# Recurrence state in four buffers, one-hot matrices with the two choices innermost, one bias product a block, and another order at the end of GpSimd's queue

## The chip, the core and the metric

The kernel runs on one core of a Trainium2 chip. The metric is the device time of one execution in microseconds, the median of three runs.

## What is computed

Input x has 32 sequences of 256 tokens with 128 features (8192 tokens). With xn = layernorm(x), the output is x + attention(xn) + experts(xn), all in fp32.

```python
q, k, v = silu(xn @ Wq.T), silu(xn @ Wk.T), silu(xn @ Wv.T)     # 16 heads of 8
f = log_sigmoid(xn @ Wf.T); k = k / max(norm(k), 1e-12)
S = exp(f) * S + k[:, None] * v[None, :]; o = q @ S             # scan over the tokens, per head
o = layernorm(o * sigmoid(xn @ Wg1.T @ Wg2.T)) * ln_w @ Wo.T
...
top_vals, top_idx = top_k(xn @ Wg + bg, 2); w = softmax(top_vals)   # 8 experts, 2 chosen
h = xn @ W0[e] + b0[e]; g = silu(xn @ W1[e] + b1[e])                # hidden size 512
y = (h * g) @ W2[e] + b2[e]; out = sum over the chosen e of w * y
```

## The kernel before

Every engine has its own program, and semaphores tie them; the order on each engine is the order in the code. Tokens go in 16 units of 512 (64 tiles of 128). There are three stages.

**Front** (0 to about 155 us). Rows are normalised, turned, split into high and low parts, and multiplied with the gate's weights; VectorE finds the two chosen experts of each token and a slot for each choice. Slots are sorted by expert in blocks of 512. To build the table slot → token, `one_hots(u)` on VectorE compares an iota with the slot's row and tile numbers (`is_row`, `is_tile`), 2 × 4 pairs of matrices a unit in two buffers; ScalarE's `rows_with_ids` scales `is_row` with the token's number (`row_id`); TensorE multiplies `row_id` and `is_tile` into the table, and between these it makes the keys (`keys_product`) and their sums of squares, while ScalarE runs `key_unit`. `front_over` is the barrier behind this stage.

**Middle.** Step u handles expert blocks 2u and 2u + 1 and unit u of the recurrence. Its 8 sub-steps v are 4 hidden chunks c for each of the two blocks q. TensorE runs `up` (two times three products of 512 columns), at c = 1 `down` of the block before and `turn_slots` of the block after, and the unit's projections. ScalarE applies the gate (`gated`), scales a finished block's rows (`scale_rows`, which signals `y_ready`), and takes the high part of turned rows (`slot_high_part`). VectorE runs in each v: `scan` (the state, two buffers by v), `hide` (the hidden tile), `kv_product`, `query_state`; once a step come `norm_keys` (the key product `k_cur`), `reset_decay`, `gate_o`, `statistics_o`, `means_o` and `inverse_std_o`.

GpSimd issues the indirect DMAs: `gather(b)` reads a block's 512 rows (four DMAs into `slot_rows`), `scatter(b)` adds a block's rows to the output (four DMAs), and `add_attention(u)` adds a unit's attention rows with one DMA. A scatter waits until all scatters before it have landed (`y_out`), since they add into the same rows.

**End.** 36 blocks exist for this input. Step 16 handles blocks 32 and 33 with no unit, and a loop runs once for blocks 34 and 35. On ScalarE, in chunk c = 2 of a block, `slot_high_part` of the next block stands ahead of `scale_rows` of the block before:

```python
                    if c == 2:
                        slot_high_part(b + 1, 1 - q)
                    gate(b, q, c, u)
                    if c == 0:
                        slot_tokens(b + 2, q)
                    if c == 2 and not (first and q == 0):
                        scale_rows(b - 1, 1 - q)
```

## Time and profile before

| | us |
|---|---|
| median of 3 runs (741.68 to 750.70) | 746.49 |
| profiled execution | 747.09 |
| its span, first to last instruction | 745.4 |
| PE busy | 603.3 (81%) |
| DVE (VectorE) busy | 606.9 (81%) |
| ACT (ScalarE) busy | 353.0 (47%) |
| POOL (GpSimd) busy | 453.9 (61%) |
| mean granted TensorE clock | 0.922 |

The busy shares are averages over stages with different limits. For GpSimd, busy is the time of its DMA instructions; it idles about 0.3 us between two of them. The profiled execution took 0.6 us more than the median, and its span is 1.7 us shorter than its time.

### The profile page before, as it was taken

The page shows a single profiled execution, that of the slowest core. Times are in us where ns is not written, and L with a number is a line of the kernel's source. Part 1 is how long each engine was busy: PE and PEld are TensorE (multiplying, and loading weights), DVE is VectorE, ACT ScalarE, POOL GpSimd, SP SyncE. Part 2 cuts the span into 40 slices and gives each one's busy share as a digit, 9 for nine tenths or more (in the row PEclk, how much of TensorE's full clock was granted, in tenths as well). Part 3 has the DMA queues.
Part 4 walks back from the last instruction along what each step waited for, and adds up shares of the span by engine and source line. Part 5 has one row for each costly group of instructions (what it writes and reads, how often), then busy time and mean ns, then how long its engine had stood idle before and what let it go on. Part 6 is the DMA issues. An engine that isn't in the chain of part 4 may idle for free. (4 is left out here: it accounts for less than half of the span.)

```text
span 745.4 us, 12902 instructions
## 1 busy us (share of the span) xinstructions
PE 603.3 (81%) x3363; PEld 449.9 (60%) x3364; DVE 606.9 (81%) x1094; ACT 353.0 (47%) x794; POOL 453.9 (61%) x344
## 2 busy tenths in 40 slices
PE   1568676765899989989889998999899899887940
PEld 0356223334677777877678676777686677666830
DVE  6997888858698989889998998999999899943210
ACT  1224557762334555445644555446545464355320
POOL 0761000042377777777777877777777787686784
PEclk9987879877899999999999999999999999999985
DMA  9898365157869799797997997989979879656633
GB/s 271 292 316 291 115 202 152 43 158 220 275 164 272 191 219 248 175 270 196 221 277 158 272 233 179 275 187 235 267 181 278 212 185 290 129 112 159 142 45 31
DMA packets 102909, 151.55 MB, mean 203 GB/s; under 512 B 16738, under 2 KB 62932, under 8 KB 96980
## 3 DMA queue, kind: packets, MB, share of 16 engines
q1 hardware_dynamic: 64212, 118.45, 51.8%
q0 software_dynamic: 34048, 24.24, 22.6%
q10 hardware_dynamic: 4608, 8.39, 3.1%
q8 instruction: 16, 0.26, 0.1%
q14 instruction: 25, 0.20, 0.1%
HBM read 115.10 MB, written 40.13 MB: 208 GB/s over the span
## 5 line engine op out<-in xcount | busy, mean ns | idle before, releaser
L585 POOL DMA_INDIRECT out_rows<-y_rows,tokens_out x144 | 238.0, 1653 | 85.3 <-issue 38.7
L569 POOL DMA_INDIRECT slot_rows<-xn_dram,tokens_in x152 | 162.8, 1071 | 161.7 <-issue 140.7
L733 ACT ACTIVATE gated<-psum,bias_cur 128x512 f32<-128x512 f32 x144 | 99.1, 688 | 241.7 <-PE psum L1193 231.1
L1086 DVE TENSOR_TENSOR_SCAN state<-decay,psum 128x512 f32<-128x512 f32 x128 | 155.9, 1218 | 10.2 <-DVE decay L1064 2.5
L1341 PE MATMUL psum<-w_cur,hidden 128*128 128x128 f32 x1152 | 159.7, 294 | 0.0
L1341 PEld LDWEIGHTS psum<-w_cur,hidden 128*128 128x128 f32 x1152 | 150.7, 204 | 0.2
L1057 DVE SCALAR_TENSOR_TENSOR hidden<-psum,bias_cur,gated 128x512 f32<-128x512 f32 x144 | 106.1, 737 | 51.1 <-ACT gated L733 43.8
L1191 PE MATMUL psum<-xs_hi,w_cur 128*128 128x512 f32 x288 | 126.7, 440 | 17.3 <-issue 10.4
L1192 PE MATMUL psum<-xs_lo,w_cur 128*128 128x512 f32 x288 | 115.5, 401 | 0.0
L1193 PE MATMUL psum<-xs_hi,w_cur 128*128 128x512 f32 x288 | 115.2, 400 | 0.0
L1191 PEld LDWEIGHTS psum<-xs_hi,w_cur 128*128 128x128 f32 x288 | 55.1, 191 | 65.5 <-issue 44.4
L1077 DVE TENSOR_TENSOR psum<-v_wide,k_cur 128x512 f32<-128x512 f32 x128 | 88.2, 689 | 2.5 <-DMA v_wide<-v_dram 2.4
L1095 DVE TENSOR_TENSOR q_state<-state,q_s 128x512 f32<-128x512 f32 x128 | 87.6, 684 | 0.0
L1339 PE MATMUL psum<-b_cur,pick 128*128 128x128 f32 x144 | 46.0, 320 | 26.3 <-DVE hidden L1057 26.3
L1193 PEld LDWEIGHTS psum<-xs_hi,w_cur 128*128 128x128 f32 x288 | 55.2, 192 | 13.6
L1192 PEld LDWEIGHTS psum<-xs_lo,w_cur 128*128 128x128 f32 x288 | 55.5, 193 | 7.8
L1339 PEld LDWEIGHTS psum<-b_cur,pick 128*128 128x128 f32 x144 | 29.3, 204 | 38.2 <-DVE hidden L1057 20.8
L1191 PE MATMUL psum<-x_hi,proj_hi 128*128 128x512 f32 (+1 forms) x96 | 46.5, 484 | 4.1 <-SPq L473 1.7
L742 ACT ACTIVATE y_rows<-psum,weight_cur 128x128 f32<-128x128 f32 x144 | 40.7, 372 | 5.3 <-PE psum L1341 5.3
L1225 PE MATMUL psum<-ident,xn_all 128*128 128x128 f32 x64 | 15.9, 396 | 32.7 <-DVE xn_all L880 32.7
L1192 PE MATMUL psum<-x_lo,proj_hi 128*128 128x512 f32 (+1 forms) x96 | 42.1, 438 | 0.0
L1193 PE MATMUL psum<-x_hi,proj_lo 128*128 128x512 f32 (+1 forms) x96 | 41.8, 435 | 0.0
(150 smaller groups left out, 798.1 us busy)
## 6 DMA issues: line engine op xcount, KB each, us to landing
w_cur<-w_dram SPq DMA_DIRECT2D x37, 1024.0 KB
v_wide<-v_dram SPq DMA_DIRECT2D x128, 256.0 KB, 5.6
w_cur<-in_w SPq DMA_DIRECT2D x37, 256.0 KB
w_dram<-w_cur SPq DMA_DIRECT2D x8, 1024.0 KB, 4.9
xn_dram<-xn_all SPq DMA_DIRECT2D x16, 272.0 KB, 5.0
xn_all<-in_x SPq DMA_DIRECT2D x16, 256.0 KB, 5.2
w_raw<-in_w SPq DMA_DIRECT2D x16, 256.0 KB, 5.4
out_rows<-in_x SPq DMA_DIRECT2D x8, 512.0 KB, 8.7
```

The costliest lines, as they stand in the source:

```text
L569: pool.indirect_dma_start(slot_rows[:, q, s], None, xn_dram, bass.IndirectOffsetOnAxis(tokens_in[:, q, s:s + 1], 0)).then_inc(rows_in[q], 16)
L585: pool.indirect_dma_start(out, bass.IndirectOffsetOnAxis(tokens_out[:, q, s:s + 1], 0), y_rows[:, q, s], None, compute_op=ALU.add).then_in ...
L733: act.activation(gated[:, c % 2], g_ps[c][:, :], ACT.Silu, bias=bias_cur[:, q, HC + c:HC + c + 1]).then_inc(gated_ready, 1)
L1057: dve.scalar_tensor_tensor(out=hidden[:, q, c], in0=h_ps[c][:, :], scalar=bias_cur[:, q, c:c + 1], in1=gated[:, c % 2], op0=add, op1=mul). ...
L1077: dve.tensor_tensor(kv_ps[:, :], v_wide[:, v], k_cur[:, par], mul).then_inc(kv_ready, 1)
L1086: dve.tensor_tensor_scan(state[:, v % 2], decay[:, par], kv_ps[:, :], 0.0, mul, add).then_inc(state_ready, 1)
L1095: dve.tensor_tensor(q_state[:, v], state[:, v % 2], q_s[:, par], mul).then_inc(qs_ready, 1)
L1191: pe.matmul(out_ps, w_h, x_h, start=True, stop=False)
L1192: pe.matmul(out_ps, w_h, x_l, start=False, stop=False)
L1193: return pe.matmul(out_ps, w_l, x_h, start=False, stop=True)
L1339: pe.matmul(rows_ps, pick2[:], b2_cur[:, q], start=True, stop=False)
L1341: ins = pe.matmul(rows_ps, hidden[:, q, c, P * s:P * s + P], w2_cur[:, q, c], start=False, stop=(c == HC - 1))
```

## The change

- `state` has four buffers by v % 4 where it had two, so that a scan waits for the query product four sub-steps back.
- In VectorE's step, `norm_keys` goes from ahead of the scan of v = 7 to between `statistics_o` and `means_o` of v = 6, and `reset_decay` from the end of v = 7 to behind its scan.
- `is_row`, `is_tile`, `row_id` and the bf16 iota get the two choices as their innermost dimension. TensorE reads them with a stride of two.
- `down` makes one bias product of 512 columns (the bias row read again for each of four groups), where it made four of 128.
- On GpSimd, step 16 no longer gathers block 35, the loop gathers 2j + 1 and 2j + 2 where it gathered 2j + 2 and 2j + 3, and the last attention addition goes from behind the loop to ahead of it, with its wait in the loop.

```diff
-        state = sb("state", [P, 2, UNIT], to=late)
+        state = sb("state", [P, STATES, UNIT], to=late)
...
-                gather(b + 3, 1)
+                if more or not isinstance(u, int) or u < UNITS:
+                    gather(b + 3, 1)
                 scatter(b, 0)
 
             pairs_in_steps(pool, step)
             step(UNITS, 0, UNITS // 2, False, False, False)
             pairs = all_pairs(pool)
+            add_attention(UNITS - 1, 1, 2 * UNITS + 1)
             with pool.Fori(UNITS + 1, pairs) as j:
+                gather(2 * j + 1, 1)
+                attention_added(UNITS - 1)
+                scatter(2 * j - 1, 1)
                 gather(2 * j + 2, 0)
-                scatter(2 * j - 1, 1)
-                gather(2 * j + 3, 1)
                 scatter(2 * j, 0)
             last = last_pair(pool)
-            add_attention(UNITS - 1, 1, 2 * last + 1)
-            attention_added(UNITS - 1)
             scatter(2 * last + 1, 1)
...
-                rows, tiles = (a[:, UT * u:UT * u + UT].rearrange("p t c -> p (t c)").unsqueeze(2)
-                               for a in (row_b, tile_b))
-                dve.tensor_tensor(is_row[:, u % 2], iota_b[:, 0:P].unsqueeze(1).broadcast_to([P, 2 * UT, P]),
-                                  rows.broadcast_to([P, 2 * UT, P]), ALU.is_equal)
+                rows, tiles = (a[:, UT * u:UT * u + UT].unsqueeze(2) for a in (row_b, tile_b))
+                dve.tensor_tensor(is_row[:, u % 2], iota_b[:, 0:P].unsqueeze(1).broadcast_to([P, UT, P, 2]),
+                                  rows.broadcast_to([P, UT, P, 2]), ALU.is_equal)
...
-                wait(dve, qs_ready, at - 1)
+                wait(dve, qs_ready, at - STATES + 1)
...
-                    pe.matmul(real_ps, row_id[:, par, m], is_tile[:, par, m], start=False, stop=False
+                    pe.matmul(real_ps, row_id[:, par, m // 2, :, m % 2], is_tile[:, par, m // 2, :, m % 2], start=False, stop=False
...
+                pe.matmul(y_ps.rearrange("p (s d) -> p s d", s=SUBS), pick2[:],
+                          b2_cur[:, q].unsqueeze(1).broadcast_to([P, SUBS, D]), start=True, stop=False)
                 for s in range(SUBS):
-                    rows_ps = y_ps[:, D * s:D * s + D]
-                    pe.matmul(rows_ps, pick2[:], b2_cur[:, q], start=True, stop=False)
```

GpSimd's queue from the scatter of block 31 on, before (`slot_rows` rows are gathers, `out_rows<-y_rows` rows scatters; the gathers are of blocks 35, 36 and 37):

```order
L585 DMA out_rows<-y_rows,tokens_out 8704x128 x4
L569 DMA slot_rows<-xn_dram,tokens_in 128x136 x4
L585 DMA out_rows<-y_rows,tokens_out 8704x128 x4
...
L569 DMA slot_rows<-xn_dram,tokens_in 128x136 x4
L336 ISA
L585 DMA out_rows<-y_rows,tokens_out 8704x128 x4
...
L569 DMA slot_rows<-xn_dram,tokens_in 128x136 x4
L336 REGISTER_ALU
L585 DMA out_rows<-y_rows,tokens_out 8704x128 x4
...
L593 DMA out_rows<-attn 128x4x128
L580 REGISTER_ALU
L585 DMA out_rows<-y_rows,tokens_out 8704x128 x4
```

The same stretch after:

```order
L586 DMA out_rows<-y_rows,tokens_out 8704x128 x8
L374 TENSOR_LOAD pairs_i
L374 ISA x2
L594 DMA out_rows<-attn 128x4x128
...
L570 DMA slot_rows<-xn_dram,tokens_in 128x136 x4
L337 ISA
L586 DMA out_rows<-y_rows,tokens_out 8704x128 x4
...
L570 DMA slot_rows<-xn_dram,tokens_in 128x136 x4
L337 REGISTER_ALU
L586 DMA out_rows<-y_rows,tokens_out 8704x128 x4
```

Scatters 31 and 32 now stand next to each other, the addition follows them, gathers 35 and 36 have moved to just ahead of scatters 33 and 34, gather 37 is gone, and scatter 35 (the last row of the program, not shown) follows scatter 34 directly.

VectorE from the statistics of v = 6 to the scan of v = 0 of the next step, before (`k_cur` is the key product, `state` the scan, `decay` the resets):

```order
L1110 BN_STATS bn_o<-psum 128x6 x4
L1118 BN_AGGR mv_o<-bn_o 128x2 x4
L1068 ISA
L1069 TENSOR_TENSOR k_cur<-k_cur,inv_cur 128x512
...
L1086 SCALAR_TENSOR_TENSOR state<-decay,psum 128x512
...
L1077 TENSOR_TENSOR psum<-v_wide,k_cur 128x512
L1095 TENSOR_TENSOR q_state<-state,q_s 128x512
L1064 MEMSET decay 128x1 x2
L1083 ISA
```

The same stretch after:

```order
L1112 BN_STATS bn_o<-psum 128x6 x4
L1070 ISA
L1071 TENSOR_TENSOR k_cur<-k_cur,inv_cur 128x512
L1120 BN_AGGR mv_o<-bn_o 128x2 x4
L1086 REGISTER_ALU
L1088 SCALAR_TENSOR_TENSOR state<-decay,psum 128x512
L1064 REGISTER_ALU
L1066 MEMSET decay 128x1 x2
```

The key product stands between statistics and aggregation, and the resets stand behind the scan of v = 7, with four more instructions between them and the scan of v = 0.

## Rows read from the trace of the kernel before

**Rows 1.** Waits from 230 to 655 us: total us, times, longest

```profile
POOL out_rows L585 <- DMA out_rows<-attn: 24.0, 14, 3.6
...
DVE hidden L1057 <- ACT gated L733: 15.5, 26, 1.9
```

**Rows 2.** Timeline of VectorE in one step: start us, us, idle before

```profile
534.01 0.66 DVE L1069 TENSOR_TENSOR k_cur<-k_cur,inv_cur 128x512 f32<-128x512 f32 x1
...
538.50 1.22 DVE L1086 TENSOR_TENSOR_SCAN state<-decay,psum 128x512 f32<-128x512 f32 x1 [0.25 <-DVE decay L1064]
...
544.04 0.70 DVE L1095 TENSOR_TENSOR q_state<-state,q_s 128x512 f32<-128x512 f32 x1
544.84 1.22 DVE L1086 TENSOR_TENSOR_SCAN state<-decay,psum 128x512 f32<-128x512 f32 x1
...
563.17 0.38 DVE L1118 BATCH_NORM_AGGREGATE mv_o<-bn_o 128x2 f32<-128x6 f32 x4 [0.19 <-DVE bn_o L1110]
563.46 0.66 DVE L1069 TENSOR_TENSOR k_cur<-k_cur,inv_cur 128x512 f32<-128x512 f32 x1
```

**Rows 3.** Timeline of GpSimd: first DMA of the scatter of block 2

```profile
231.12 1.62 POOL L585 DMA_INDIRECT out_rows<-y_rows,tokens_out  x1 [1.31 <-ACT tokens_out L745]
```

**Rows 4.** Timeline of GpSimd at the end

```profile
688.46 1.02 POOL L569 DMA_INDIRECT slot_rows<-xn_dram,tokens_in  x1 [0.30 <-issue]
...
693.57 1.62 POOL L585 DMA_INDIRECT out_rows<-y_rows,tokens_out  x1 [0.30 <-issue]
...
704.96 0.94 POOL L569 DMA_INDIRECT slot_rows<-xn_dram,tokens_in  x1 [0.30 <-issue]
...
728.34 1.38 POOL L593 DMA_DIRECT2D out_rows<-attn  x1 [2.24 <-DMA out_rows<-y_rows,tokens_out]
733.59 1.66 POOL L585 DMA_INDIRECT out_rows<-y_rows,tokens_out  x1 [3.88 <-DMA out_rows<-attn]
```

**Rows 5.** GpSimd's groups by line: busy us, mean ns, idle before by releaser

```profile
L593 POOL DMA_DIRECT2D out_rows<-attn x16 | 23.0, 1436 | 9.6 <-ACT attn L790 4.4 <-issue 2.9 <-DMA out_rows<-y_rows,tokens_out 2.2
```

**Rows 6.** Timeline of TensorE around a down product

```profile
673.22 0.39 PE L1193 MATMUL psum<-xs_hi,w_cur 128*128 128x512 f32 x1
673.46 0.22 PE L1339 MATMUL psum<-b_cur,pick 128*128 128x128 f32 x1
...
674.38 0.31 PE L1339 MATMUL psum<-b_cur,pick 128*128 128x128 f32 x1
674.52 1.10 PE L1341 MATMUL psum<-w_cur,hidden 128*128 128x128 f32 x8
```

**Rows 7.** Windows, the down product at 388.7: busy by engine, PEclk, DMA, GB/s

```profile
388.70:392.10 3.40, 3.38 (x20) 3.38 (x20) 3.39 (x6) 0.00 (x0) 2.52 (x2) 0.64 1.06 309
```

**Rows 8.** Groups by line and shape

```profile
L678 ACT ACTIVATE row_id<-is_row,token_c 128x256 bf16<-128x256 bf16 x64 | 27.2, 495 | 9.5 <-DVE is_tile L1011 9.5
...
L1011 DVE TENSOR_TENSOR is_tile<-iota_b,tile_b 128x1248 bf16<-128x1248 bf16 x16 | 23.2, 1450 | 0.0
...
L1009 DVE TENSOR_TENSOR is_row<-iota_b,row_b 128x1024 bf16<-128x1024 bf16 x16 | 19.5, 1221 | 6.3 <-PE psum L1294 6.3
...
L1294 PEld LDWEIGHTS psum<-is_tile,row_id 128*128 128x128 bf16 x128 | 8.6, 103 | 32.3 <-ACT row_id L678 24.9 <-issue 7.2
...
L1341 PEld LDWEIGHTS psum<-w_cur,hidden 128*128 128x128 f32 x1152 | 150.7, 204 | 0.2
...
L918 DVE CAST proj_hi<-proj_raw 128x640 fp32r<-128x640 f32 x1 | 0.5, 459 | 0.0
```

**Rows 9.** Timeline of ScalarE in the one-hot stretch

```profile
119.13 1.70 ACT L678 ACTIVATE row_id<-is_row,token_c 128x256 bf16<-128x256 bf16 x4 [1.72 <-DVE is_tile L1011]
```

**Rows 10.** Timeline of TensorE: turning of block 36's rows

```profile
707.72 0.66 PE L1318 MATMUL psum<-ident,slot_rows 128*128 128x128 f32 x4 [0.40 <-DMA slot_rows<-xn_dram,tokens_in]
```

**Rows 11.** Timeline of ScalarE: rows of blocks 34 and 35 ready

```profile
710.69 0.22 ACT L745 COPY tokens_out<-token_of 128x4 uint32 x1
...
718.28 0.21 ACT L745 COPY tokens_out<-token_of 128x4 uint32 x1
```

More of the change, by code:

```diff
@@ L123, in build @@
         first_use.close()
-        is_row = sb("is_row", [P, 2, 2 * UT, P], BF16, to=early)
-        row_id = sb("row_id", [P, 2, 2 * UT, P], BF16, to=early)
+        is_row = sb("is_row", [P, 2, UT, P, 2], BF16, to=early)
+        row_id = sb("row_id", [P, 2, UT, P, 2], BF16, to=early)
         xn_all = sb("xn_all", [P, TILES, XW], to=early)
@@ L189, in build @@
         zero_b = sb("zero_b", [P, TABLE], BF16, to=early)
-        is_tile = sb("is_tile", [P, 2, 2 * UT, REAL], BF16, to=early)
+        is_tile = sb("is_tile", [P, 2, UT, REAL, 2], BF16, to=early)
         ss = sb("ss", [P, TILES * H], to=early)
@@ L507, in _ @@
                     next_block(2 * j + q, q)
-            for q in range(2):
-                sp.wait_ge(rows_in[q], 64 * pairs + 64)
+            sp.wait_ge(rows_in[0], 64 * pairs + 64)
+            sp.wait_ge(rows_in[1], 64 * pairs)
             sp.wait_ge(w_in[0], 16 * pairs + 16)
@@ L544, in _ @@
             pool.tensor_copy(below[:], below_raw[:]).then_inc(pool_consts, 1)
-            pool.tensor_copy(iota_b[:], iota[:]).then_inc(pool_consts, 1)
+            pool.tensor_copy(iota_b[:], iota[:, 0:REAL].unsqueeze(2).broadcast_to([P, REAL, 2])).then_inc(pool_consts, 1)
             pool.tensor_copy(pick2[:], pick_raw[:]).then_inc(pool_consts, 1)
@@ L1084, in scan @@
                 dve.wait_ge(kv_ready, at + 1)
-                wait(dve, qs_ready, at - 1)
-                dve.tensor_tensor_scan(state[:, v % 2], decay[:, par], kv_ps[:, :], 0.0, mul, add
+                wait(dve, qs_ready, at - STATES + 1)
+                dve.tensor_tensor_scan(state[:, v % STATES], decay[:, par], kv_ps[:, :], 0.0, mul, add
                                        ).then_inc(state_ready, 1)
@@ L1094, in query_state @@
                 wait(dve, collected, at - 7)
-                dve.tensor_tensor(q_state[:, v], state[:, v % 2], q_s[:, par], mul).then_inc(qs_ready, 1)
+                dve.tensor_tensor(q_state[:, v], state[:, v % STATES], q_s[:, par], mul).then_inc(qs_ready, 1)
             def gate_o(u, par):
@@ L1141, in step @@
                     q, c = v // HC, v % HC
-                    if v == 7 and more:
-                        norm_keys(u + 1, 1 - par, k + par)
                     if full:
                         scan(u, par, v)
+                    if v == 7 and more:
+                        reset_decay(u + 1, 1 - par)
                     if c == 1:
@@ L1162, in step @@
                             statistics_o(u - 1)
-                            means_o(u - 1)
+                    if v == 6 and more:
+                        norm_keys(u + 1, 1 - par, k + par)
+                    if v == 6 and not first:
+                        means_o(u - 1)
                     if v == 0 and exists(u - 2):
                         inverse_std_o(u - 2)
-                    if v == 7 and more:
-                        reset_decay(u + 1, 1 - par)
             dve.wait_ge(front_over, 1)
@@ L1336, in down @@
                 pe.wait_ge(w2_in[q], 48 * k + 48)
+                pe.matmul(y_ps.rearrange("p (s d) -> p s d", s=SUBS), pick2[:],
+                          b2_cur[:, q].unsqueeze(1).broadcast_to([P, SUBS, D]), start=True, stop=False)
                 for s in range(SUBS):
-                    rows_ps = y_ps[:, D * s:D * s + D]
-                    pe.matmul(rows_ps, pick2[:], b2_cur[:, q], start=True, stop=False)
                     for c in range(HC):
-                        ins = pe.matmul(rows_ps, hidden[:, q, c, P * s:P * s + P], w2_cur[:, q, c],
-                                        start=False, stop=(c == HC - 1))
+                        ins = pe.matmul(y_ps[:, D * s:D * s + D], hidden[:, q, c, P * s:P * s + P], w2_cur[:, q, c],
+                                        start=False, stop=(s == SUBS - 1 and c == HC - 1))
                 ins.then_inc(down_done, 1)
```

10 lines of the change are left out of this document (6 added, 4 removed).

## The prediction

> **What bounds the kernel now.** I read the waits of the long middle stretch, then the timelines of the engines that stand in them, then the first and the last stretch, where the change works on other code. In the middle (230 to 655 us) a step handles two expert blocks and one unit of the recurrence. VectorE hardly idles there: 15.5 us for ScalarE's gate in 425 us [rows 1]. One of its steps, key product to key product, takes 563.46 − 534.01 = 29.45 us where TensorE's clock stays up [rows 2]. GpSimd is just as full though its busy share is lower: between its DMA instructions it idles 0.30 us each, and it waits 24.0 us, in 14 waits, for its own attention transfer to land [rows 1]. From the scatter of block 2 (231.12) to that of block 32 (693.57) it needs 462.45/15 = 30.83 us a step [rows 3, 4]. What it waited for others in that time stands mostly ahead of the attention addition: 4.4 + 2.9 = 7.3 us [rows 5]. Without it a step is 30.3 us. So two engines bound the middle together, and GpSimd's own chain is the longer by almost 1 us a step. The change gives GpSimd's middle steps nothing.
>
> **VectorE's steps.** With two state buffers a scan waits until the query product just ahead of it has finished. The query product at 544.04 lasts 0.70 us and the scan starts at 544.84, 0.10 after its end; where nothing is awaited the next instruction starts 0.09 before the end (aggregation 563.17 + 0.38, key product 563.46) [rows 2]. With four buffers that is 0.19 us for each of the four scans a step with nothing in between; the other four are covered now. The key product, moved between statistics and aggregation, covers the aggregation's wait of 0.19, and the scan of v = 7 then follows the aggregation. The decay resets, moved behind that scan, cost what they cost, but the scan of v = 0 no longer waits 0.25 us for them [rows 2]. Sum: 4 × 0.19 + 0.19 + 0.25 = 1.2 us a step. The key product comes earlier than its keys need to: these are loaded a step ahead, so that wait costs nothing.
>
> One section of the Trainium skill speaks against this term: "VectorE: DVE Perf Modes", The DRAIN you can't avoid, says that chained copies took the same time with a semaphore after each as with one after the last, though it adds that an operation which isn't held starts earlier. Taken at its first words it would make this term zero. The two gaps above, 0.10 us after the end and 0.09 us before it, disagree.
>
> **One bias product a block.** Now four of 128 columns; each but the first pushes the rest back by 0.14 us (674.38 to 674.52), the first by 0.06 to 0.17. Then one of 512 columns: products of that width follow each other at 0.24 us (673.22 to 673.46) [rows 6]. A down product shortens by 0.5 to 0.6 − 0.24 = 0.3 us. It lies on the chain down, up, gate, hidden for which VectorE waits, and keeps TensorE from using up the 1.2 us.
>
> **What of it reaches the end.** Only what GpSimd waits for others. Its first long wait, at an attention addition, comes after some 1.5 steps; by then VectorE is 1.8 us ahead, and up to 1.7 more if the stretch at 0.64 of the clock [rows 7], which follows a wait of TensorE for the hidden tile, no longer comes. After that wait, 3.2 us long, the rest of the 7.3 us goes too, about 4.1. That makes 6 to 7.6; I take **−7** for the middle. What is late next is GpSimd: TensorE will wait for gathered rows in most steps.
>
> **One-hots.** VectorE's two comparisons a unit take 1221 and 1450 ns for 1024 and 1248 elements [rows 8]: 1.02 ns an element, some 0.17 us fixed. With the two choices innermost, all three operands have neighbouring bf16 numbers in a row, where one had a single number repeated. The trace shows VectorE at a faster rate in a cast: 640 elements in 459 ns, where 1.02 ns each would be 650 [rows 8]. Bounds: unchanged (2.67 us a unit), or the element part halved (0.69 + 0.81 = 1.50). I take the second; the cast is the nearest row of unit step on both sides.
>
> By the Trainium skill ("Vector Engine (DVE) Microarchitecture Reference", Performance modes) 16-bit operands of unit step pass two elements a cycle, and one element read again and again as a second source only one. The rows before agree with the second half; none shows the first.
>
> What it is worth is what ScalarE waits for the comparisons, 9.5 us in all [rows 8]. Where that wait is longest, 1.72 us [rows 9], VectorE had itself been held by TensorE, and 1.2 us less leaves 0.5; some 1.4 us stay in all. So **−8** (bounds 0 and −9.5). ScalarE is the bound after. The table's end and the barrier `front_over` come earlier by the same.
>
> TensorE now reads both one-hots at a stride of two. A weight load takes 103 ns for bf16 and 204 for fp32, twice the bytes [rows 8]: bounds 0 and +0.10 us for each of 128, hidden while ScalarE is the bound; 0 taken. GpSimd's cast of the iota, wider now, ends tens of us before its first use.
>
> **The end.** Here the change costs. Now four gathers stand between any two scatters and hide the landing. After: scatter 31, scatter 32, the last attention rows, gather 35, scatter 33, gather 36, scatter 34, scatter 35. Prices: four gathers 4.8 us (688.46 to 0.3 before 693.57), four scatters 7.2 (from there to the gathers that end at 705.90, less these), a scatter's landing 2.24, the addition 1.4 + 0.3 [rows 4]; gathers' end to turning 1.8 (707.72) [rows 10]; turning to the scaled rows of the block two before 3.2 (710.91), to the last block's rows 10.8 (718.49) [rows 11]; from 740.8, the last scatter's end, to the span's end 4.6. From the end of scatter 31 (688.15): landing, scatter 32 from 690.4 to 697.6; landing, addition at 699.9; gather 35 from 701.6 to 706.4; turned 708.2. Scatter 33 needs block 33's rows, which ScalarE scales only after that turning: 711.4 to 718.7. Gather 36 ends 723.8, turned 725.6; scatter 34 from 728.8 to 736.1; landing; scatter 35, its rows ready at 736.4, from 738.3 to 745.6; end 750.2 against 745.4. The gather saved (5.1 us) and the addition taken out of the very end are more than eaten by new stops. TensorE starts cold after two of them, up to 0.9 us each. I take **+6** (bounds +4.8 and +6.6).
>
> **Sum**, against the profiled execution's own 747.1 us (0.6 above the median of three): 747.1 − 8 − 7 + 6 = **738 us**, −1.2%.
>
> **Rivals.** (1) GpSimd isn't the bound, because its waits for its own transfers shrink with the rest: 15 steps give 1.2 us each, 747.1 − 8 − 18 + 6 = 727. For: these waits range up to 3.6 us [rows 1]. Against: the mean of 30.3 over 15 steps. 10%. (2) The comparisons stay at their rate: 747.1 − 7 + 6 = 746. For: no row shows a two-input operation faster. 13%. (3) Taking VectorE's waits away frees nothing; each instruction then starts no earlier. The middle gives 2 us by the bias product: 747.1 − 8 − 2 + 6 = 743. Against: the two gaps of rows 2. 12%. (4) **Slower**: TensorE reads the strided one-hots at half rate. Each of a unit's 8 products costs 0.10 us for the load and about as much for its columns: 1.6 us a unit against the 1.2 that VectorE gives back on the same loop of two buffers. From 0.15 us a product on it decides the stage's sign: 16 × 0.4 = +6, so 747.1 + 6 − 7 + 6 = 752. For: the loop is tight [rows 9]. Against: nothing else reads slower. 7%. (5) The end loses nothing, as landings shorten once fewer transfers run: 747.1 − 8 − 7 = 732. Against: two of the stops are chains through TensorE and ScalarE. 8%. The forecast keeps 50%.
>
> Rival (3) is what the section on the DRAIN would make of it. On rival (4) the Trainium skill is on the other side: "TensorE: Matmul & The Clock Gate", Weight-path perf modes, has the fast load work on strided columns; no row here shows a strided load.
>
> **Numbers.** A measurement of this kernel tells about 1% (7.5 us) from no change. Under 739: 60% of the forecast's cases, (1), (5) and a little of (3): 0.50. Above 754: the far side of (4) and of the end: 0.05. The range of 730 to 749 leaves out (1), (4) and the tails of the others.
>
> **What would show it.** `is_row` near 0.7 and `is_tile` near 0.8 us, ScalarE's wait for them under 2 us; the scan 0.6 us after the query product's start; one bias product; GpSimd without waits ahead of the attention addition after 300 us and steps of 30.3 us; TensorE waiting for `slot_rows` from 330 us on; stops before scatters 32, 33, 34 and 35. It is wrong if GpSimd's step falls under 30 us, or if the end isn't longer.

## Result and profile after

| | median us | runs |
|---|---|---|
| before | 748.6 | 4 |
| changed | 753.6 (747.1 to 758.7) | 4 |

The ratio is 1.013 (95% interval 1.008 to 1.018): slower by 1.3%, small but clear of noise, where 738 us and a gain of 1.2% were forecast. In this section and in all experiments, ratios leave out runs disturbed by the chip's slower state, so a ratio can differ from the quotient of the medians. The profiled execution of the changed kernel is its shortest, 747.1 us with a span of 745.4, the same as the one before. So the two traces compare a gain in the front with losses behind it that cancel it; the runs beside it show that the losses are usually larger.

**The front** did what was forecast. The groups of the one-hots, by line and shape (busy us, mean ns, idle before by releaser), which answer to [rows 8]:

```profile
L680 ACT ACTIVATE row_id<-is_row,token_c 128x256 bf16<-128x256 bf16 x64 | 26.5, 494 | 0.9 <-DVE is_tile L1013 0.9
...
L1297 PE MATMUL psum<-is_tile,row_id 128*128 128x156 bf16 x128 | 16.8, 243 | 9.5 <-ACT row_id L680 8.2
L1013 DVE TENSOR_TENSOR is_tile<-iota_b,tile_b 128x1248 bf16<-128x1248 bf16 x16 | 12.8, 801 | 0.0
L1011 DVE TENSOR_TENSOR is_row<-iota_b,row_b 128x1024 bf16<-128x1024 bf16 x16 | 11.1, 691 | 14.2 <-PE psum L1297 14.2
L1297 PEld LDWEIGHTS psum<-is_tile,row_id 128*128 128x128 bf16 x128 | 8.0, 100 | 24.7 <-ACT row_id L680 22.8 <-issue 1.7
```

The comparisons take 691 and 801 ns instead of 1221 and 1450, ScalarE's wait for them fell from 9.5 to 0.9 us, and a load of the strided weights takes 100 ns, not more than before. The first projection behind `front_over` starts at 144.5 us instead of 155.5, and the first scatter at 192.6 instead of 202.9.

**The middle** did not. GpSimd's groups from the scatter of block 2 to that of block 30, 14 steps; first before (432.7 us), then after (433.8):

```profile
L585 POOL DMA_INDIRECT out_rows<-y_rows,tokens_out x112 | 186.6, 1666 | 62.9 <-issue 29.6 <-DMA out_rows<-attn 24.0 <-DMA out_rows<-y_rows,tokens_out 8.1
L569 POOL DMA_INDIRECT slot_rows<-xn_dram,tokens_in x112 | 122.6, 1095 | 34.1 <-issue 33.5 <-ACT attn L790 0.6
L593 POOL DMA_DIRECT2D out_rows<-attn x14 | 20.1, 1439 | 7.3 <-ACT attn L790 4.4 <-issue 2.9
```

```profile
L586 POOL DMA_INDIRECT out_rows<-y_rows,tokens_out x112 | 185.5, 1656 | 70.3 <-DMA out_rows<-attn 29.8 <-issue 26.5 <-DMA out_rows<-y_rows,tokens_out 13.4
L570 POOL DMA_INDIRECT slot_rows<-xn_dram,tokens_in x112 | 125.5, 1120 | 34.1 <-issue 32.8 <-DMA out_rows<-y_rows,tokens_out 1.2
L594 POOL DMA_DIRECT2D out_rows<-attn x14 | 20.5, 1465 | 0.0
```

The 7.3 us that the addition waited for others are gone, as forecast. But the waits for GpSimd's own transfers to land rose from 24.0 + 8.1 to 29.8 + 13.4 us (the 13.4 holds some 3 us of the usual pauses of 0.30 us; waits over 0.35 us alone went from 31.8 to 39.9), and the gathers take 1120 ns instead of 1095. VectorE did get faster: where nothing holds it a step is 27.9 to 28.2 us (before 29.45), and the scan, which before stood idle 10.2 us in all, now follows at once (the page's group of the scan). The waits from 230 to 655 us show what is late instead (total us, times, longest):

```profile
PE psum L1321 <- DMA slot_rows<-xn_dram,tokens_in: 29.8, 14, 5.3
POOL out_rows L586 <- DMA out_rows<-attn: 29.8, 14, 3.7
...
DVE bn_o L1112 <- PE psum L1373: 22.7, 9, 5.2
DVE hidden L1059 <- ACT gated L736: 17.2, 34, 1.7
```

```profile
L1088 DVE TENSOR_TENSOR_SCAN state<-decay,psum 128x512 f32<-128x512 f32 x128 | 154.8, 1209 | 0.1
```

TensorE waits for gathered rows and VectorE for TensorE, so both are late with GpSimd.

**The end.** From the end of scatter 31 to the end of the span it was 57.2 us; now it is 66.5. GpSimd's timeline, the first instruction of each scatter behind scatter 31 and the addition (start, us, idle before), answering to [rows 4]:

```profile
681.56 1.55 POOL L586 DMA_INDIRECT out_rows<-y_rows,tokens_out  x1 [2.69 <-DMA out_rows<-y_rows,tokens_out]
...
692.05 1.38 POOL L594 DMA_DIRECT2D out_rows<-attn  x1 [3.37 <-issue]
...
705.21 1.64 POOL L586 DMA_INDIRECT out_rows<-y_rows,tokens_out  x1 [6.60 <-issue]
...
724.22 1.62 POOL L586 DMA_INDIRECT out_rows<-y_rows,tokens_out  x1 [6.66 <-issue]
...
734.01 1.56 POOL L586 DMA_INDIRECT out_rows<-y_rows,tokens_out  x1 [2.56 <-DMA out_rows<-y_rows,tokens_out]
```

Five stops, 21.9 us together. The two of 6.6 us are chains through TensorE and ScalarE ("issue" only says that no single event is seen). TensorE had idled ahead of both (10.8 and 6.8 us), and these windows show the granted clock (last but two columns) near the lower level of 1.2 GHz:

```profile
700.00:705.00 5.00, 4.85 (x15) 4.00 (x16) 1.45 (x2) 2.62 (x8) 0.00 (x0) 0.58 0.00 0
719.00:724.00 5.00, 4.83 (x14) 3.92 (x15) 1.44 (x2) 2.40 (x7) 0.00 (x0) 0.50 0.01 3
```

So from turning to scaled rows it takes 704.38 − 700.15 = 4.2 us, where it took 3.2 before at full clock.

### The profile page after: what moved, and what is told of

Read it like the earlier page. It is cut to its first block and busy times, and to the rows that moved or that the text cites. A ratio compares the mean times of both kernels' runs of the same rounds, so it can differ in the third digit from the quotient of the medians.

```text
span 745.4 us, 12677 instructions
## 1 busy us (share of the span) xinstructions
PE 593.2 (80%) x3255; PEld 439.6 (59%) x3256; DVE 580.8 (78%) x1094; ACT 353.1 (47%) x794; POOL 453.1 (61%) x340
## 5 line engine op out<-in xcount | busy, mean ns | idle before, releaser
L1194 PE MATMUL psum<-xs_hi,w_cur 128*128 128x512 f32 x288 | 129.8, 451 | 17.2 <-issue 12.1
L1344 PEld LDWEIGHTS psum<-w_cur,hidden 128*128 128x128 f32 x1152 | 135.8, 194 | 2.1
L1344 PE MATMUL psum<-w_cur,hidden 128*128 128x128 f32 x1152 | 136.0, 277 | 0.0
L1195 PE MATMUL psum<-xs_lo,w_cur 128*128 128x512 f32 x288 | 118.7, 412 | 0.0
L1196 PE MATMUL psum<-xs_hi,w_cur 128*128 128x512 f32 x288 | 117.6, 408 | 0.0
L1194 PEld LDWEIGHTS psum<-xs_hi,w_cur 128*128 128x128 f32 x288 | 57.1, 198 | 68.5 <-issue 48.7
L1321 PE MATMUL psum<-ident,slot_rows 128*128 128x128 f32 x148 | 27.0, 312 | 52.0 <-DMA slot_rows<-xn_dram,tokens_in 52.0
L1196 PEld LDWEIGHTS psum<-xs_hi,w_cur 128*128 128x128 f32 x288 | 57.2, 198 | 14.2
L1195 PEld LDWEIGHTS psum<-xs_lo,w_cur 128*128 128x128 f32 x288 | 57.5, 200 | 8.3
L1321 PEld LDWEIGHTS psum<-ident,slot_rows 128*128 128x128 f32 x148 | 19.5, 158 | 62.5 <-DMA slot_rows<-xn_dram,tokens_in 60.1
L719 ACT ACTIVATE xs_hi<-psum 128x512 fp32r<-128x512 f32 x37 | 22.3, 604 | 66.5 <-PE psum L1321 66.4
L1051 DVE TENSOR_TENSOR xs_lo<-psum,xs_hi 128x512 fp32r<-128x512 f32 x37 | 25.1, 678 | 22.3 <-ACT xs_hi L719 22.3
```

Source lines behind the costliest of these rows:

```text
L1194: pe.matmul(out_ps, w_h, x_h, start=True, stop=False)
L1195: pe.matmul(out_ps, w_h, x_l, start=False, stop=False)
L1196: return pe.matmul(out_ps, w_l, x_h, start=False, stop=True)
L1321: ins = pe.transpose(t_ps[:, P * s:P * s + P], slot_rows[:, q, s, 0:D], ident[:])
L1344: ins = pe.matmul(y_ps[:, D * s:D * s + D], hidden[:, q, c, P * s:P * s + P], w2_cur[:, q, c], start=False, stop=(s == SUBS - 1 and c == H ...
```

## The experiments

After each name: median of this kernel, of the kernel before on the same chip, and the ratio with its interval. Waits in the middle are summed where they are over 0.35 us: "for others" are those for rows or tiles of another engine, "own landings" those until GpSimd's own transfers have landed. "Middle" is the time from the first DMA of block 2's scatter to that of block 30's in the profiled execution; "instructions" is the duration of GpSimd's 238 DMA instructions in it, and "excess" is what its gathers take over 0.98 us and its scatters over 1.56 us, their usual durations, in sum. All of these come from one execution for each kernel; the middle of two kernels that differ only elsewhere came out up to 4 us apart.

### Each part alone

**e1_onehots** (741.2; 746.7; 0.984, 0.977 to 0.991). Only the one-hots:

```diff
-is_row = sb("is_row", [P, 2, 2 * UT, P], BF16, to=early)
+is_row = sb("is_row", [P, 2, UT, P, 2], BF16, to=early)
...
-    pe.matmul(real_ps, row_id[:, par, m], is_tile[:, par, m], ...
+    pe.matmul(real_ps, row_id[:, par, m // 2, :, m % 2], is_tile[:, par, m // 2, :, m % 2], ...
```

> The kernel before with only the one-hots changed (choices innermost, iota doubled, strided operands of TensorE). Theory A (parts add up): the front barrier comes 10 to 11 us earlier, as in the changed kernel (144.5 against 155.5 us), the middle and the end stay, so 0.985 to 0.99 of the time before. Theory B (GpSimd, started earlier, loses time to its own transfers): the first scatter is 10 us earlier, but block 30's scatter only 5 us or less; 0.993 to 1.0. Comparisons 0.69 and 0.80 us in both.

The first scatter starts at 189.9 us. Over the traces it starts at 188.5 to 195.9 us with the new one-hots (mean of 12: 192) and at 193.4 to 202.9 without (mean of 7, e18's left out: 199), so the part gives about 7 us and one pair of traces may show 3 more or less. The ratio says more, 1.6% or 12 us; the medians differ by 5.6 us. The middle is 433.6 us, as before. Yet VectorE's code there is unchanged, and GpSimd's waits changed all the same: for others from 10.7 to 3.3 us, for its own landings from 31.8 to 40.6. Theory A holds for the time. Theory B's loss in the middle is 1 us at most. So the wait for others, which the forecast took for 7.3 us to be gained, is not a constant of this middle: the same code waited 10.7 us in the trace before, 3.3 here and 5.1 in e14, and the landings made up for it each time (31.8, 40.6, 40.5).

**e2_states** (753.3; 746.7; 1.011, 1.007 to 1.016). Four buffers and VectorE's new order:

```diff
-                wait(dve, qs_ready, at - 1)
+                wait(dve, qs_ready, at - STATES + 1)
...
+                    if v == 6 and more:
+                        norm_keys(u + 1, 1 - par, k + par)
```

> The kernel before with only VectorE's part: four state buffers, key product and decay resets moved. VectorE's step shortens by 1.2 us where nothing else holds it. Theory A (GpSimd's own step is 30.3 us and constant): its waits for others, 7.3 us, go; 0.99. Theory B (what GpSimd no longer waits for others it waits for its own landings): scatter of block 2 to scatter of block 30 stays at 432 to 434 us, the waits for the attention landing rise from 24 to about 30 us; 0.997 to 1.003.

Slower than either theory: middle 440.0 us, 7 more than before. Waits for others 0.5 us, own landings 45.1, instructions 332.6 against 329.3.

**e3_bias** (743.0; 746.7; 0.996, 0.992 to 0.999). One bias product a block:

```diff
-                    pe.matmul(rows_ps, pick2[:], b2_cur[:, q], start=True, stop=False)
+                pe.matmul(y_ps.rearrange("p (s d) -> p s d", s=SUBS), pick2[:],
+                          b2_cur[:, q].unsqueeze(1).broadcast_to([P, SUBS, D]), start=True, stop=False)
```

> The kernel before with only the one bias product a block. 0.3 us less TensorE work a block in a chain that VectorE waits for 15.5 us in the middle. Theory A: 0 to 2 us, 0.998 to 1.0. Rival: a shorter down product lets TensorE turn the gathered rows earlier, which speeds GpSimd where it waits for that: up to 4 us, 0.995.

Middle 428.6 us, in the shortest of its 12 executions. By the medians and the ratio it gives a little, 3 us, between the two expectations.

**e14_end_only** (755.5; 748.5; 1.015, 1.009 to 1.021). Only the end:

```diff
+            add_attention(UNITS - 1, 1, 2 * UNITS + 1)
             with pool.Fori(UNITS + 1, pairs) as j:
+                gather(2 * j + 1, 1)
+                attention_added(UNITS - 1)
+                scatter(2 * j - 1, 1)
                 gather(2 * j + 2, 0)
-                scatter(2 * j - 1, 1)
-                gather(2 * j + 3, 1)
                 scatter(2 * j, 0)
```

> The kernel before with only the order of the last gathers, scatters and the last attention addition changed. Theory: the 9.3 us that the two profiles show between the end of scatter 31 and the end of the span are the order's own, 1.010 to 1.015. As first forecast: +6, 1.008. Rival (part of them came from the faster middle): under 1.005.

From the end of scatter 31 to the end of the span: 755.1 − 687.1 = 68.0 us, 10.8 more than before.

**e4_old_end** (742.4; 746.7; 0.992, 0.988 to 0.996). The changed kernel with the diff of e14 undone:

```diff
-                if more or not isinstance(u, int) or u < UNITS:
-                    gather(b + 3, 1)
+                gather(b + 3, 1)
```

> The changed kernel with only the order of the last gathers, scatters and the last attention addition put back as before. If the end costs what the two profiles show (57.2 us from the end of scatter 31 to the end of the span before, 66.5 after), this kernel takes 9 us less than the changed one: 738 us in a profile, 0.988 to 1.0 of the time before (the changed kernel stands at 1.013). If the longer end was only a late state of transfers and not the order, it stays at 1.01. The middle should look as in the changed kernel: 30.9 to 31.1 us a step.

57.5 us from the end of scatter 31, as before. So the end costs the changed kernel 2% and everything else together is worth 0.8%. Middle 437.4.

**e7_no_states** (739.0; 747.5; 0.981, 0.974 to 0.988). One-hots and bias product without e2's and e14's diffs.

> The kernel before with the one-hots and the bias product changed and nothing else: two state buffers, VectorE's old order, the old end. If the states' part costs what it cost alone (1.1%) in company too: 0.98 of the time before (0.984 times 0.9955), against 0.992 of the same kernel with four state buffers. If it costs only alone: 0.992.

As the product says. Middle 428.1, against 437.4 of e4, which differs from it only by VectorE's part. That part costs in company too, though the two intervals touch (0.988) and the medians, each over the kernel before, lie only 0.5% apart.

### Why a faster VectorE costs

**e15_moves_only** (748.1; 748.5; 1.000, 0.996 to 1.004) and **e16_buffers_only** (757.7; 748.5; 1.015, 1.010 to 1.019) take e2 apart: the first has the lines from `norm_keys` on of its diff, the second the wait.

> The kernel before with only VectorE's order changed (norm of the keys behind the statistics, decay resets behind the scan), two state buffers. Both parts together cost 1.1%. If the order carries it (the norm of the keys waits for a load that lands later): 1.008 to 1.012 and VectorE waits for that load. If the faster step as such carries it, each part alone gives less of it: 1.002 to 1.006.

> The kernel before with only four state buffers for two. If the shorter step as such (0.8 of the 1.2 us) carries the 1.1% of both parts: 1.005 to 1.01. If the moves carry it: 1.0.

The buffers alone cost all of it, and more than expected: middle 446.5.

**e17_four_old_wait** (748.0; 749.1; 0.999, 0.995 to 1.003) and **e18_four_unused** (746.1; 749.1; 0.988, 0.978 to 0.997). Against e16:

```diff
-                wait(dve, qs_ready, at - STATES + 1)
+                wait(dve, qs_ready, at - 1)
```

and for e18 also `state[:, v % 2]` in place of `state[:, v % STATES]`.

> The kernel before with four state buffers used in turn, but the scan still waits for the query product just ahead of it. If it is the wait's end that costs (VectorE runs from its query product into its scan with no gap; GpSimd's DMA instructions take 338.9 us in the middle of the four-buffer kernel against 329.2 before, and the step is shorter): 1.0, and those instructions take 320 to 330 us. If the rotation over four buffers or the 4 KB more per partition costs: 1.015 as with four buffers alone.

> The kernel before with room for four state buffers of which two are used, the wait as before, so that only the places of the tiles behind them in SBUF differ. If the placement costs: 1.015. By the other two theories: 1.0.

It is the wait, neither the rotation nor the placement: with it kept, four buffers cost nothing. (That e18's ratio lies under 1 is not explained; the medians are 0.4% apart.) GpSimd's groups in the middle, of e16 (446.5 us) and of e17 (438.2):

```profile
L586 POOL DMA_INDIRECT out_rows<-y_rows,tokens_out x112 | 188.3, 1681 | 74.1 <-DMA out_rows<-attn 29.8 <-issue 27.8 <-DMA out_rows<-y_rows,tokens_out 14.2
L570 POOL DMA_INDIRECT slot_rows<-xn_dram,tokens_in x112 | 130.6, 1166 | 34.1 <-issue 33.5 <-DMA out_rows<-y_rows,tokens_out 0.6
```

```profile
L586 POOL DMA_INDIRECT out_rows<-y_rows,tokens_out x112 | 186.3, 1663 | 72.0 <-DMA out_rows<-attn 33.8 <-issue 27.9 <-DMA out_rows<-y_rows,tokens_out 8.3
L570 POOL DMA_INDIRECT slot_rows<-xn_dram,tokens_in x112 | 122.2, 1091 | 34.1 <-issue 32.5 <-DMA out_rows<-y_rows,tokens_out 0.9 <-ACT tokens_out L746 0.6
```

The waits are alike; the instructions take 10.4 us more, most of it in the gathers (1166 against 1091 ns). An example from e16, a gather of GpSimd, and below it VectorE's timeline of the same time:

```profile
336.75 1.06 POOL L570 DMA_INDIRECT slot_rows<-xn_dram,tokens_in  x1 [0.30 <-issue]
338.11 2.11 POOL L570 DMA_INDIRECT slot_rows<-xn_dram,tokens_in  x1 [0.30 <-issue]
```

```profile
338.08 0.69 DVE L1078 TENSOR_TENSOR psum<-v_wide,k_cur 128x512 f32<-128x512 f32 x1
338.68 0.69 DVE L1096 TENSOR_TENSOR q_state<-state,q_s 128x512 f32<-128x512 f32 x1
339.28 1.21 DVE L1087 TENSOR_TENSOR_SCAN state<-decay,psum 128x512 f32<-128x512 f32 x1
```

The gather, which else takes 0.98 to 1.06 us, takes 2.11 while VectorE runs two products with both operands in SBUF and, without a gap, the scan. In e17 the scan starts 0.10 us after the product's end.

Twelve kernels have full loads and this order of products: four with the wait removed (the changed one, e2, e4, e16) and eight that keep it (the one before, e1, e3, e7, e12, e14, e15, e17). In their middles, gathers that meet neither the query product nor the scan take 0.01 us over their usual 0.98 (296 of them). Those that meet all of the query product and part of the scan take 0.45 us over it (197): 0.54 without the wait, 0.40 with it. Scatters that meet at least nine tenths of both take 0.77 us longer without the wait (19) and 0.62 with it, and this is rarer (6 in eight traces). The instructions take 331.5 to 339.1 us in the four (mean 333.7), 321.2 to 329.3 in the eight (mean 325.7); the middles are 439.4 and 432.7 us in the mean. So the removed wait lengthens the instructions by 8 us, and e16, where it is 10, is the largest of the four.

The Trainium skill speaks of this in "SBUF — State Buffer", Who interferes with whom: a VectorE instruction with two inputs in SBUF contends with a GpSimd instruction that reads SBUF. The lengthened gathers agree. The section also tells of a probe in which such a product did not stall a DMA; for these indirect DMAs the measurement decides, 0.98 us became 2.11.

**e11_query_psum** (738.2; 748.6; 0.990, 0.986 to 0.994) is e9 below (query product ahead of the key product, on e4) with two edits more: the key product waits for the query product, and that one reads a tile in PSUM in place of the state. The second takes one of the two products out of that class:

```diff
+                wait(dve, qs_ready, at - 1)
...
-                dve.tensor_tensor(q_state[:, v], state[:, v % STATES], q_s[:, par], mul).then_inc(qs_ready, 1)
+                dve.tensor_tensor(q_state[:, v], kv_ps[:, :], q_s[:, par], mul).then_inc(qs_ready, 1)
```

> As the run with the query product ahead of the key product on four state buffers, but that product reads the key product's PSUM tile in place of the state (so the attention part of the output is not the reference's); with one wait more, 0.2 us a key product. VectorE's step about 31 us then bounds by itself if it is charged in full (28.1 + 1.5 + 1.5). Theory: with one operand in PSUM the product holds GpSimd up no more: the excess of its DMA instructions over 0.98 and 1.56 us falls from 26 to under 8 us in the middle. Rival: it stays above 20. The time is 0.97 to 0.99 by the theory, 1.0 or more by the rival.

```profile
L586 POOL DMA_INDIRECT out_rows<-y_rows,tokens_out x112 | 180.5, 1612 | 78.1 <-issue 26.2 <-DMA out_rows<-attn 25.8 <-DMA out_rows<-y_rows,tokens_out 23.7
L570 POOL DMA_INDIRECT slot_rows<-xn_dram,tokens_in x112 | 114.2, 1019 | 34.1 <-issue 33.1 <-ACT attn L792 0.6 <-DMA out_rows<-y_rows,tokens_out 0.3
```

Instructions 314.7 us, the least of all; the excess is 10 us where the theory said under 8 and the rival over 20. But the operand's place is not shown to be the cause: the added wait starts the key product 0.13 us after the query product's end, where in e9 it starts 0.08 before it (the two products of one sub-step, in e9 and below it in e11). A run with the wait alone would tell; there is none. And the middle is 434.6 us: the waits took it back (landings 51.8), and VectorE's step of 30.0 to 31.3 us now bounds as well.

```profile
407.96 0.68 DVE L1096 TENSOR_TENSOR q_state<-state,q_s 128x512 f32<-128x512 f32 x1
408.56 0.69 DVE L1078 TENSOR_TENSOR psum<-v_wide,k_cur 128x512 f32<-128x512 f32 x1
```

```profile
408.46 0.68 DVE L1097 TENSOR_TENSOR q_state<-psum,q_s 128x512 f32<-128x512 f32 x1
409.28 0.70 DVE L1079 TENSOR_TENSOR psum<-v_wide,k_cur 128x512 f32<-128x512 f32 x1
```

**e9_query_ahead** (742.7; 748.6; 0.994, 0.991 to 0.998) and **e10_query_ahead_two** (740.2; 748.6; 0.992, 0.989 to 0.996) only change the neighbours, on e4 and on e7:

```diff
+                    if v > 0 and full:
+                        query_state(u, par, v - 1)
                     if full:
                         if v + 1 < HD:
                             kv_product(u, par, v + 1)
-                    if v > 0 and full:
-                        query_state(u, par, v - 1)
```

> The changed kernel with the end as before, and VectorE's query product put ahead of the key product, so that it no longer stands right before the scan. In eight traces a DMA instruction of GpSimd that overlaps the query product (both operands and the result in SBUF) and then the scan takes 0.45 to 0.8 us longer, one that overlaps neither 0.01; with four buffers nothing parts the two, and the sum over the middle is 24 to 28 us, with two buffers and the bias product 20. Theory (VectorE's all-SBUF product, run straight into the scan, holds up GpSimd's descriptor writing): the sum falls to 15 or less, the middle from 437 to 425, in all 0.975 to 0.985 of the time before, although VectorE's step grows by 1.5 us as the scan now follows the key product it needs. Rival (the overlap is chance, GpSimd's time is set by its queue): the sum stays at 24 to 28 and the time at 0.99.

> The kernel with two state buffers, new one-hots, the one bias product and the old end (0.981 before), with the query product ahead of the key product. Theory: VectorE's step is no longer than before (the scan waits for the key product instead of the query product), GpSimd's excess falls from 20 to about 12 us, 0.97. Rival: no change, 0.98.

Both missed. The excess fell from 26.7 to 17.4 us with four buffers and rose from 20.0 to 23.7 with two; now the key product, whose operands are in SBUF too, stands ahead of the scan, which starts 0.03 us after its end. The landings rose to 48.8 us in e9, and neither is faster than its base (0.992 and 0.981).

The two traces suggest which product it is. Here gathers that meet all of the query product and no scan take 0.03 us longer (28), those that meet all of the key product 0.33 us (44). In the twelve kernels with the old order it was the key product that cost 0.03 us (129, no scan). So the time seems to go with the second of two products that follow each other without a gap, whichever it is; a product with both operands in SBUF is not enough, as the first one is such a product too. In e11 the key product stands second as well, and it costs nothing (0.01 us for 7 gathers, 0.02 for 37 scatters): either the 0.13 us ahead of it or the PSUM operand of the product before did that.

### Why what is saved comes back as landings

**e5_small_values** (720.7; 747.5; 0.969, 0.962 to 0.975), on e4:

```diff
-sp.dma_start(v_wide[:, v], rows.unsqueeze(1).broadcast_to([H, HD, UNIT]))
+sp.dma_start(v_wide[:, v, 0:UNIT // 16], rows[:, 0:UNIT // 16].unsqueeze(1).broadcast_to([H, HD, UNIT // 16]))
```

> The changed kernel with the end as before, and SyncE's value loads after the first unit cut to a sixteenth of their bytes (32 of 512 tokens; the rest of each value tile stays that of the first unit, so the attention part of the output is not the reference's). Theory (GpSimd's transfers land later because the value loads, four of 256 KB in one go, leave within 2 us of them): the waits for the attention landing fall from 27.6 us to about 17 (1.2 each), those for scatters' landings from 14 to 10 or less, the middle (scatter of block 2 to scatter of block 30) from 437 to 420 us or less, in all 0.97 of the time before. Rival (GpSimd's time is its own descriptor writing, whatever SyncE loads): the middle stays within 4 us of 437.

Windows from 230 to 650 us, of the changed kernel and of e5 (the last three columns are PEclk, the DMA engines' busy share, GB/s):

```profile
230.00:650.00 420.00, 380.25 (x2212) 293.74 (x2205) 379.42 (x645) 217.27 (x505) 320.06 (x231) 0.96 0.87 217
```

```profile
230.00:650.00 420.00, 387.41 (x2305) 302.52 (x2304) 382.35 (x651) 224.27 (x523) 332.05 (x241) 0.98 0.72 163
```

With 0.72 instead of 0.87 to 0.90 of the DMA engines busy, the waits for landings halve (41.7 to 21.6 us), those for scatters among them go wholly, and the middle is 417.4 (e4: 437.4). The transfers are the third resource near its limit. When they leave seems to matter as well: over the 84 attention additions in the middles of the first six traces (before, after, e1 to e4), the time from the addition's start to the next scatter, two gathers and the wait, is 5.7 us in the mean where SyncE issues at most 256 KB of loads from 1 us before to 2 us after it (44 of them, 5.2 to 6.5 us), and 8.0 us where it issues more than 600 KB (15, 7.0 to 9.4 us). An example is the addition at 418.87 of the changed kernel, whose four value loads leave at 418.44:

```profile
418.44 2.93 SPq L467 DMA_DIRECT2D v_wide<-v_dram  x4
```

```profile
418.87 1.47 POOL L594 DMA_DIRECT2D out_rows<-attn  x1
...
427.81 1.64 POOL L586 DMA_INDIRECT out_rows<-y_rows,tokens_out  x1 [3.73 <-DMA out_rows<-attn]
```

**e13_small_two** (728.4; 748.5; 0.974, 0.968 to 0.979). The same cut on e7.

> The kernel with two state buffers, new one-hots, the one bias product and the old end, with the value loads after the first unit cut to a sixteenth of their bytes (so the attention part of the output is not the reference's). With four buffers and VectorE's new order that cut gave 0.969 of the time before. Theory (with full loads the DMA engines are busy 87 to 90% of the middle, and what VectorE gains is taken back by later landings): with the loads light the two-buffer kernel is no longer the faster one, 0.97 to 0.98, and its GpSimd waits for others again. Rival (four buffers cost time by themselves, whatever the transfers): 0.955 to 0.962, ahead by the same 0.5 to 1%.

With light loads the two-buffer kernel is no longer ahead by 1% but, if anything, behind (0.974 against 0.969; the intervals overlap). Middle 426.0 against 417.4: the four-buffer kernel waits 2.1 us for others where this one waits 5.9, and its landings take no more for it (21.6 against 21.1). This speaks for the theory. It isn't pure: the two-buffer kernel's instructions take 334.3 us, more than the other's 329.6, against what e16 and e17 show with full loads. How much interference there is depends on how the two engines' steps lie to each other.

**e8_values_early** (803.2; 747.5; 1.075, 1.071 to 1.080), on e4:

```diff
                     e = load_up(2 * u + q + 1, 1 - q)
+                    for v in range(4 * q, 4 * q + 4):
+                        load_values(u + 1, v)
                     wait(sp, down_done, 2 * u + q)
                     load_down(2 * u + q + 1, 1 - q, e)
```

> The changed kernel with the end as before, and SyncE's four value loads of a block moved ahead of its wait for the down product, right behind the next block's up weights, so that they leave some us earlier than the attention addition and not with it. Theory (collision in time): attention waits near 1.2 us each, 17 in all instead of 27.6; the middle 430 or less, 0.98, if the scatters do not take the collision over. Rival (any load in flight does it, the bytes count and not when they leave): attention and scatter waits together stay at 40 to 45 us, the middle at 434 to 440, 0.99.

```profile
ACT gated L740 <- DMA bias_cur<-in_biases: 111.7, 12, 10.2
```

A miss with a plain cause: the next block's biases are issued behind the value loads, and ScalarE waits 111.7 us for them. The attention waits did fall to 17.3 us, 1.2 each, but in a kernel this slow that proves little. So that the moment of the loads matters, and not only their bytes, rests on the 84 additions above and on no run.

**e6_five_gathers** (746.3; 747.5; 0.998, 0.995 to 1.002), on e4:

```diff
                 gather_subs(0, SUBS // 2, SUBS)
+                gather_subs(1, 0, 1)
                 attention_added(u - 2)
                 scatter(b - 1, 1)
-                gather(b + 3, 1)
+                gather_subs(1, 1, SUBS)
```

> The changed kernel with the end as before, and one more gather (the first of the next block) behind the attention addition, before its landing is waited for: three instead of two. Theory (GpSimd alone bounds the middle): each attention wait falls by 1.0 to 1.3 us where it is longer, 27.6 to about 13 us; three gathers instead of four then cover scatter b-1's landing, so those waits grow by a few us; the middle 437 to 425 to 430, 0.98 of the time before. Rival (VectorE or TensorE bounds it too): what GpSimd gains turns up as waits for others ahead of the attention addition, the middle stays at 434 or more.

The attention waits fell to 16.4 us as expected, those for scatters rose from 14.1 to 17.7. The profiled middle is shorter (429.5), but this is the shortest of the kernel's 12 executions, and over all of them it is not faster than e4. Where the gain went is open.

### A better end

**e12_short_end** (731.8; 748.6; 0.983, 0.978 to 0.988), on e7:

```diff
+            gather_begin(2 * UNITS + 4, 0)
+            add_attention(UNITS - 1, 1, 2 * UNITS + 1)
+            gather_subs(0, SUBS // 2, SUBS)
+            attention_added(UNITS - 1)
+            scatter(2 * UNITS + 1, 1)
+            scatter(2 * UNITS + 2, 0)
+            scatter(2 * UNITS + 3, 1)
```

> The kernel with two state buffers, new one-hots and the one bias product (0.981 before), with a third end: gather 35 stays where it was, the last attention addition is issued within gather 36 as in the middle's steps, then scatters 33, 34 and 35 follow each other (written out for this routing's 36 blocks, no loop). From the end of scatter 31: gather, scatter 32, gather 36 with the addition, its landing 1.2, scatter 33, landing 2.2, scatter 34, landing, scatter 35: 51.5 us to the end of the span against 57.2 before and 66.5 in the changed kernel; 0.973. If landings at the end grow or block 35's rows become ready later than scatter 34 lands, 0.98.

52.1 us from the end of scatter 31 (671.85) to the end of the span (723.9), as worked out; the stops are

```profile
692.75 1.63 POOL L585 DMA_INDIRECT out_rows<-y_rows,tokens_out  x1 [1.54 <-DMA out_rows<-attn]
...
702.49 1.55 POOL L585 DMA_INDIRECT out_rows<-y_rows,tokens_out  x1 [2.52 <-DMA out_rows<-y_rows,tokens_out]
...
712.18 1.55 POOL L585 DMA_INDIRECT out_rows<-y_rows,tokens_out  x1 [2.56 <-DMA out_rows<-y_rows,tokens_out]
```

Its median is the lowest of the kernels that compute everything, 2.2% under the kernel before on its chip; the end is written for the 36 blocks of this input alone. The ratio's interval overlaps that of e7, so the end's own gain is shown by the trace, not by the ratio.

## Why the prediction was wrong

- **What bounds the kernel.** "Two engines bound the middle together" was half right. GpSimd is the bound, but its chain contains the landings of its own transfers, and the DMA engines are 0.87 to 0.90 busy in the middles of the first six kernels. That share was not read for the forecast. "Without it a step is 30.3 us" took durations and landings as constants; they aren't.
- **What of it reaches the end, −7: the step that failed.** It measured +1 in the profile, a step of GpSimd 31.0 us where 30.3 was forecast. Two causes. First, the waits for others went and the waits for landings rose by as much (10.7 + 31.8 us before, 1.5 + 39.9 after). e1 and e14 show this exchange with the middle's code untouched, e5 that the landing waits hang on the load of the DMA engines. So what GpSimd had waited for others was mostly time in which its transfers landed. Second, the removed wait itself costs: e16 against e17, 1.5%, with DMA instructions of GpSimd 10.4 us longer. That the wait costs is shown; why the instructions lengthen is known only so far as that they meet the second of two adjoining products of VectorE and the scan. "The change gives GpSimd's middle steps nothing" overlooked that it takes something from them. With the moves, VectorE's part costs 1.1%.
- **VectorE's steps, −1.2 us each.** Right: 27.9 to 28.2 us where free. The rival that no instruction would start earlier is refuted; the gaps of rows 2 had it right.
- **One bias product.** Taken as a mere cover; it is the only part that helps the middle, by 0.45% alone (0.1 to 0.8%).
- **One-hots, −8.** Right in mechanism: durations and ScalarE's wait as forecast, −11 us in this pair of profiles, about −7 in the mean of the traces. The slower rival (strided operands at half rate) is refuted: a load takes 100 ns, and the products that follow take 243 ns in the mean, 258 before.
- **The end, +6.** Right in mechanism, sized too small: +9.3 in this trace, +10.8 in e14. Its steps alone gave +4.8, TensorE's clock at up to 0.9 us each after two stops the upper bound of +6.6. The clock took twice 1.0 us from turning to rows, so all of that came; missing were landings of 2.69, 3.37 and 2.56 us where 2.24 was charged each time (1.9 together), and 0.6 us in smaller pieces.
- **The sum.** −7 (front, by the traces) −3 (bias) +8 (states) +11 (end) gives +9 us, 1.2%, against 1.3% measured. With e1's own ratio for the front (0.984, −12 us) it gives +4 us, 0.6%, just under the measured interval; the parts are known no better than that. The forecast's range ended at 749 because the middle was given no way to be a loss.

Open: what in two adjoining products holds GpSimd's instruction up (e11 leaves the gap and the operand's place apart from each other untested), whether the moves take back part of what the buffers cost (1.011 against 1.015 lies within the intervals), and how large each share of the middle is in a given run, since one kernel's traces can differ by some microseconds there.

## What to carry to other kernels

A wait of an engine that issues DMAs may be time in which its transfers land; before a saving there is booked, read the DMA engines' busy share and ask whether the landing wait grows by as much. A gap between two VectorE instructions can be what keeps GpSimd's DMA instructions short, so a faster VectorE is to be priced on GpSimd's instructions as well. At a kernel's end a stop that empties TensorE can be paid twice, once as a wait and once at the lower clock: here twice 1.0 us.

## What the runs showed of the hardware

- An indirect DMA instruction of GpSimd takes 0.98 us (gather) or 1.56 us (scatter) undisturbed, and up to 1.14 and 1.16 us more while VectorE runs two adjoining products with both operands in SBUF and then the scan; the cost is seen at the second product (0.33 us a gather in e9 and e10) and not with the first (0.03). With the first product's operand in PSUM and 0.13 us between the two (e11), the means fall to 1019 and 1612 ns.
- bf16 comparisons of VectorE with all operands of unit step take 0.55 to 0.57 of the time that they took with a single number repeated (691 against 1221 ns, 801 against 1450).
- TensorE loads bf16 weights at a stride of two in 100 ns, packed in 103.
- From the attention addition to the next scatter it takes 8.0 us in the mean where more than 600 KB of loads leave around it, 5.7 us where at most 256 KB do.
